# A transformer-style block on one core: prologue rebuilt, block 1's scores on TensorE, one schedule for all blocks

## The chip, the cores and the metric

The kernel runs on one NeuronCore of a Trainium2 chip. The metric is the device time of one execution in microseconds (us), as the median of several runs. TensorE is called PE, VectorE DVE, ScalarE ACT, GpSimd POOL, and SyncE SP, as in the profile; SP and ACT issue DMAs here. A core has 128 SBUF partitions.

## What is computed

8192 tokens of 512 features, in 16 slices of 512 tokens that attend within themselves in a special way (the reshape makes keys of the queries, and the softmax runs over tokens), then a projection, a LayerNorm, an FFN of width 2048 and a second LayerNorm:

```python
q = x @ Wq.T + _pe(S, D)[:, None, None, :]
q5 = jnp.swapaxes(q.reshape(H, Wd, S, NH, depth), 2, 3)
k_t = jnp.swapaxes(q5, 3, 4)
bmm_qk = jnp.einsum('hwink,hwijm->hwinm', q5 * scale, k_t)
qk = jax.nn.softmax(bmm_qk, axis=-1)
qk = jnp.einsum('hwink,hwijm->hwinm', qk, k_t)
attn_weights = jax.nn.softmax(qk, axis=-1)
out = jnp.einsum('hwijk,hwikn->hwijn', attn_weights, q5)
attn_out = out.reshape(S, H, Wd, NH * depth) @ Wfc.T
o1 = _ln(x + attn_out, g1, be1)
ffn = jax.nn.relu(o1 @ W1.T + b1) @ W2.T + b2
return _ln(o1 + ffn, g2, be2)
```

The einsums sum over an index of their own for the keys, so the first attention needs only the sum of a key over its features: a score per token and head, x times the row sums of Wq (`wr_c`), 8 per token. A softmax over the 512 tokens of a block weighs x, the weighted x goes through Wq, and one row per head goes through W_fc, whose columns are summed over the heads (`wfcF`).

## The kernel before

16 blocks (`NB`) of 512 tokens. A block is `xb` of 128 partitions by 4 x 512 in one of two slots. Its FFN goes in 16 steps j (`NJ`) of 128 hidden features. In step j PE runs `ffn1` for step j + 1 (12 matmuls into `hps`, line 885) and `ffn2` for step j (12 matmuls into `acc`, lines 897, 898, 902). Precision comes from splitting operands in a high and a low f16 part: o1 as `oT` high and low, W1 as `w1hi` and `w1lo`, W2 as `w2hi` and `w2lo`, the hidden part as `hhi` and `hlo`. The attention of block b + 1 is woven into block b's steps: `weighted_x`, `project_q` and `project_out` on PE; on DVE `scores` (32 instructions of a block, line 453), `scores_max`, `scores_shift`, `e_parts`, `xbar_out`, `head_rows`, `add_attention`, `stats`, `layer_norm1` and `o1_low`; on ACT `hidden`, the copies and exponentials. The high and low part of o1 are in `gz`, in the memory of `xp`, and two transposing DMAs on SP (`turn`, line 210) carry them to `oT`.

All order is written by hand: each engine has its own queue, in which instructions stand in program order, and semaphores between them. An instruction that waits holds back all behind it on its engine. Block 0 differs from the others. It has its own step function on DVE (`first_block_steps`), in which block 1's attention lags by three to four steps of j and block 2's scores come late; PE has the same lag.

The prologue before the first `ffn1` does, for block 0, what the loop does for the others, and splits the weights. PE transposes x of block 0 (line 918) and computes its scores with `wr_c` (line 924); for the later blocks DVE computes them with `wrB`, the row sums spread over all partitions by PE (`spread_wr`, line 910) and copied by ACT (`copy_wr`). The scores' maximum over partitions is an all-reduce on POOL (`token_max`, line 256). W_fc's sums over heads are one DVE reduction with a strided view (line 658) and a copy. x is split in three bf16 parts: ACT copies the first (`x_part1`), DVE subtracts (`x_rest`), ACT copies the second (`x_part2`), DVE subtracts again (`x_part3`).

The scales of the splits are powers of two from bounds. ACT squares W1 and W2 by quarters with a sum per partition (`sum_squares`, line 360), DVE does W2's last quarter, POOL all-reduces the sums (lines 269, 275) and takes roots as powers (lines 272, 277), and DVE makes the power of two (`power_of_two`, lines 607 to 613) and the constants `c1` and `c2`. W1 as it is loaded lies in the memory in which `w2` is made, so a part of W2 can be written only when the quarters of W1 that lie there are split: `W1_PLACE` says where quarters lie, and `high_w2` and `low_w2` wait for two quarters of W1 at a time.

## Time and profile before

| | us |
|---|---|
| Three runs, median | 1507.57 |
| Lowest, highest | 1506.16, 1508.91 |
| Profiled execution | 1505.79 |
| Its span | 1504.0 |
| PE busy in it | 1414.6 (94%) |
| DVE busy | 1037.4 (69%) |
| ACT busy | 502.9 (33%) |
| POOL busy | 78.0 (5%) |

The span runs from the first to the last instruction that the profiler shows; the execution's time has 1.8 more around it. Busy shares are means over the whole span. The waits of PE and the rows of the timeline tell more about a single stretch.

### The profile page before, as it was taken

To read this page: it belongs to the slowest core of one execution; us is meant where nothing else is said; L and a number is where in the kernel's file an instruction comes from. 1 tells how busy PE (TensorE), PEld (TensorE's weight loads), DVE (VectorE), ACT (ScalarE), POOL (GpSimd) and SP (SyncE) were. 2 spreads that over 40 slices of the span, in tenths; PEclk is the share of its full clock that TensorE was granted. 3 is DMA by queue.
4 is the path that set the end of the run, shared out by engine and by line. 5 is a ranking of instruction groups with operands and counts; after the bars stand their busy time and mean duration, and the time that the engine had idled before them with its cause. 6 is when DMAs were issued, how large, how long until landed. Compare 5 with 4: busy or idle time off the path is not lost.

```text
span 1504.0 us, 21957 instructions
## 1 busy us (share of the span) xinstructions
PE 1414.6 (94%) x8116; PEld 668.9 (44%) x8116; DVE 1037.4 (69%) x2222; ACT 502.9 (33%) x630; POOL 78.0 (5%) x98
## 2 busy tenths in 40 slices
PE   4379799999999999999999999999999999999996
PEld 3134344444444444444444444444444444444442
DVE  6587877677777767777776777777677767754424
ACT  5353323323333332423333232333324233342331
POOL 0110000000000000000000000000000000000001
PEclk7589999999999999999999999999999999999998
DMA  9210201111020101102010110202011020100100
GB/s 350 61 59 1 59 24 42 24 59 30 29 59 29 47 14 59 29 29 60 29 48 12 59 30 29 59 29 57 4 59 29 29 60 29 26 3 29 29 29 28
DMA packets 79443, 66.60 MB, mean 44 GB/s; under 512 B 67808, under 2 KB 68064, under 8 KB 75360
## 3 DMA queue, kind: packets, MB, share of 16 engines
q1 hardware_dynamic: 78176, 63.45, 14.0%
q10 hardware_dynamic: 1152, 1.59, 0.4%
q8 instruction: 76, 1.25, 0.3%
q14 instruction: 39, 0.32, 0.1%
HBM read 31.47 MB, written 16.78 MB: 32 GB/s over the span
## 4 chain that ended last, share of the span: by engine, by line
PE 89%; DVE 3%; issue 2%; ACT 1%; POOL 0%; DVEq 0%; POOLq 0%
PE hps L885 43%; PE acc L897 14%; PE acc L898 14%; PE acc L902 14%; PE aux L843 1%; PE aux L863 1%; DVE scr L453 1%; PE aux L874 1%; DVE w L626 0%; DVE w1lo L620 0%; PE aux L866 0%; ACT w L375 0%; DVE cc L701 0%; DVE y L813 0%; PE aux L848 0%
## 5 line engine op out<-in xcount | busy, mean ns | idle before, releaser
L885 PE MATMUL hps<-oT,w1hi 128*128 128x512 f16 x2048 | 613.1, 381 | 34.6 <-DMA oT<-xp 26.3
L342 ACT ACTIVATE hhi<-hps,b1S,cc 128x512 f16<-128x512 f32 x256 | 199.0, 777 | 906.2 <-PE hps L885 906.2
L571 DVE TENSOR_TENSOR hlo<-hf,hhi 128x512 f16<-128x512 f32 x256 | 176.7, 691 | 359.9 <-ACT hf L346 359.9
L897 PE MATMUL acc<-w,hhi 128*128 128x512 f16 x1020 | 388.5, 381 | 15.5 <-DVE w L626 8.5
L885 PE MATMUL hps<-oT,w1lo 128*128 128x512 f16 x1024 | 389.2, 380 | 0.0
L898 PE MATMUL acc<-w,hhi 128*128 128x512 f16 x1020 | 388.5, 381 | 0.0
L885 PEld LDWEIGHTS hps<-oT,w1hi 128*128 128x128 f16 x2048 | 200.2, 98 | 272.0 <-DMA oT<-xp 27.4
L453 DVE SCALAR_TENSOR_TENSOR scr<-xb,wrB 128x512 f32<-128x512 f32 x480 | 305.7, 684 | 0.0
L902 PE MATMUL acc<-w,hlo 128*128 128x512 f16 x1020 | 263.3, 381 | 3.2 <-DVE hlo L571 3.2
L346 ACT ACTIVATE hf<-hps,b1S,cc 128x512 f32<-128x512 f32 x256 | 196.9, 769 | 0.0
L897 PEld LDWEIGHTS acc<-w,hhi 128*128 128x128 f16 x1020 | 99.8, 98 | 136.7 <-DVE w L626 9.1
L885 PEld LDWEIGHTS hps<-oT,w1lo 128*128 128x128 f16 x1024 | 100.5, 98 | 131.0 <-issue 11.7
L902 PEld LDWEIGHTS acc<-w,hlo 128*128 128x128 f16 x1020 | 100.0, 98 | 125.1 <-DVE hlo L571 4.2
L898 PEld LDWEIGHTS acc<-w,hhi 128*128 128x128 f16 x1020 | 100.0, 98 | 120.4 <-issue 6.3
L595 DVE SCALAR_TENSOR_TENSOR y<-acc,cc,o1b 128x512 f32<-128x512 f32 x60 | 40.9, 744 | 34.2 <-PE acc L902 34.2
L262 POOL TENSOR_SCALAR var_eps<-mv 128x4 f32<-128x4 f32 x31 | 11.3, 366 | 769.4 <-DVE mv L548 632.5
L558 DVE SCALAR_TENSOR_TENSOR yz<-yz,rstd,be1B 128x512 f32<-128x512 f32 x64 | 43.7, 745 | 4.1 <-POOL rstd L264 4.1
L256 POOL PARTITION_ALL_REDUCE mxB<-rmx x16 | 18.4, 1147 | 540.4 <-issue 540.4
L553 DVE SCALAR_TENSOR_TENSOR yz<-yz,mv,g1B 128x512 f32<-128x512 f32 x64 | 43.7, 745 | 0.0
L563 DVE SCALAR_TENSOR_TENSOR xp<-yz,sc,xp 128x2048 f16<-128x2048 f32 x16 | 37.6, 2350 | 8.2 <-ACT xp L333 8.2
L582 DVE SCALAR_TENSOR_TENSOR y<-y,mv,g2B 128x512 f32<-128x512 f32 x60 | 42.2, 744 | 0.0
L586 DVE SCALAR_TENSOR_TENSOR y<-y,rstd,be2B 128x512 f32<-128x512 f32 x60 | 42.2, 744 | 0.0
(130 smaller groups left out, 781.8 us busy)
## 6 DMA issues: line engine op xcount, KB each, us to landing
xb<-in_x SPq DMA_DIRECT2D x16, 1024.0 KB, 5.0
out_y<-y SPq DMA_DIRECT2D x15, 1024.0 KB, 4.5
w<-in_w1T SPq DMA_DIRECT2D x4, 1024.0 KB, 19.9
y<-in_w2T SPq DMA_DIRECT2D x2, 1024.0 KB, 9.6
o1b<-in_w2T SPq DMA_DIRECT2D x2, 1024.0 KB, 15.6
peb<-in_pe_parts SPq DMA_DIRECT2D x16, 96.0 KB, 5.7
w1lo<-in_wqT SPq DMA_DIRECT2D x1, 1024.0 KB, 6.2
w1lo<-in_wfc SPq DMA_DIRECT2D x1, 1024.0 KB, 13.6
```

Of the source, the lines that this page charges most:

```text
L342: act.activation(hhi[:, s], hps[s][:, :], ACT.Relu, bias=b1S[:, j:j + 1], scale=c1).then_inc(hhi_ready, 1)
L346: act.activation(hf[:, s], hps[s][:, :], ACT.Relu, bias=b1S[:, j:j + 1], scale=c1).then_inc(hf_ready, 1)
L453: dve.scalar_tensor_tensor(scr[:, i % 2], xb[:, slot, t], 1.0, wrB[:, h], ALU.mult, ALU.mult, accum_out=rr[:, t, h:h + 1]).then_inc(r_read ...
L553: dve.scalar_tensor_tensor(yz[:, t], yz[:, t], mv[:, 0, t, 0:1], g1B[:, :], ALU.subtract, ALU.mult).then_inc(zg_ready, 1)
L558: dve.scalar_tensor_tensor(yz[:, t], yz[:, t], rstd[:, 0, t:t + 1], be1B[:, :], ALU.mult, ALU.add).then_inc(z_ready, 1)
L571: dve.tensor_tensor(hlo[:, s], hf[:, s], hhi[:, s], ALU.subtract).then_inc(hlo_ready, 1)
L582: dve.scalar_tensor_tensor(y2[:, t], y2[:, t], mv[:, 1, t, 0:1], g2B[:, :], ALU.subtract, ALU.mult).then_inc(z2g_ready, 1)
L586: dve.scalar_tensor_tensor(y2[:, t], y2[:, t], rstd[:, 1, t:t + 1], be2B[:, :], ALU.mult, ALU.add).then_inc(out_ready, 1)
L885: mm = te.matmul(hps[s][:, :].rearrange("p (t k) -> p t k", t=NT), w[:, c, cols_], oT[:, slot, o, :, c], start=(k == 0), stop=(k == 3 * NC ...
L897: te.matmul(acc[t][:, :], hhi[:, s, tok], w2hi[:, j], start=(j == 0), stop=False)
L898: te.matmul(acc[t][:, :], hhi[:, s, tok], w2lo[:, j], start=False, stop=False)
L902: mm = te.matmul(acc[t][:, :], hlo[:, s, tok], w2hi[:, j], start=False, stop=(j == NJ - 1))
```

## The change

Only the prologue, block 0 and the names around them change; the steps of the later blocks keep their order.

- SP loads x of block 0 ahead of Wq, and takes the three rows b2, g2 and be2 over from ACT, as its last loads. x of block 2 is loaded as soon as block 1's scores are done.
- Block 0's first part of x isn't copied: it is a view on the upper 16 bits of each f32 (`x_top0`). DVE subtracts it, ACT copies the second part, and the second subtraction is POOL's.
- W_fc's sums are POOL's: four additions, of 1024, 512, and twice 256 elements per partition.
- Block 0's maximum over partitions: PE transposes `rmx`, DVE reduces it on 8 partitions (`topmax`) and multiplies it into a diagonal (`topdiag`), and a matmul with ones writes it to `acc[2]`, from which `scores_shift` reads. The sums of squares go over partitions through a matmul with ones, too; ACT squares W2's last quarter. POOL's three reductions before `token_max(1)` go.
- `add_attention(0)` and `stats` stand ahead of the scale's chain, `low_w1(0)` behind o1's split, which goes by halves on ACT and DVE.
- Block 1's scores: PE transposes x (16 matmuls) before `ffn1(0)` and multiplies with `wr_c` between `ffn1(0)` and `ffn1(1)`. DVE's 32 instructions for them go.
- `w2` is laid out by quarters, so that each quarter lies where the same quarter of W1 was, and `high_w2(q)` and `low_w2(q)` wait for `w1lo_ready` q + 1. The quarters 1 to 3 of both are spread over steps 0 to 8.
- `first_block_steps` goes. Block 0 runs the other blocks' schedule, with its own table of scores for block 2.

```diff
-        w2 = sb("w2", [P, 2, NJ, D], f16)
-        w2hi, w2lo = w2[:, 0], w2[:, 1]
+        w2 = sb("w2", [P, 4, 2, 4, D], f16)
...
-        W1_PLACE = (0, 2, 1, 3)
+        x_top0 = xb[:, 0].rearrange("p t f -> p (t f)").bitcast(bf16).rearrange("p (t f) -> p t f", t=NT)[:, :, 1::2]
+        xT1_st = xb[:, 0]
...
+            load_x(0, 0)
             sp.dma_start(wqT_st, wqT.rearrange("(c p) n -> p c n", p=P)).then_inc(dma_wqT, 16)
-            load_x(0, 0)
...
             turn(0, 0)
+            sp.wait_ge(r1_done, 1)
+            load_x(2, 0)
             sp.wait_ge(w2hi_ready, 1)
             sp.wait_ge(w2lo_ready, 1)
             sp.dma_start(w2_split_st[3], w2_v[3]).then_inc(dma_w2_again, 16)
-            next_x(2, 0)
...
-            token_max(0)
-            pool.wait_ge(squares_ready, 1)
-            pool.partition_all_reduce(norm2[:, 0:2], sq[:, 0:2], P, RADD).then_inc(norm2_ready, 1)
-            pool.wait_ge(norm2_ready, 1)
+            pool.wait_ge(x2_ready, 1)
+            pool.wait_ge(d1_ready, 1)
+            pool.tensor_tensor(xp[:, 2], yz[:, :, :], xp[:, 1], ALU.subtract).then_inc(x3_ready, 1)
+            pool.wait_ge(dma_wfc, 16)
+            pool.tensor_tensor(wfc_st[:, :, 0:256], wfc_st[:, :, 0:256], wfc_st[:, :, 256:512], ALU.add).then_inc(wfcF_ready, 1)
+            pool.wait_ge(wfcF_ready, 1)
+            pool.tensor_tensor(wfc_st[:, :, 0:128], wfc_st[:, :, 0:128], wfc_st[:, :, 128:256], ALU.add).then_inc(wfcF_ready, 1)
+            pool.wait_ge(wfcF_ready, 2)
+            for a in range(2):
+                pool.tensor_tensor(wfcF[:, :, a], wfc_st[:, :, 0:64], wfc_st[:, :, 64:128], ALU.add).then_inc(wfcF_ready, 1)
+            pool.wait_ge(norm2_ready, 2)
...
+            dve.wait_ge(rmxT_done, 1)
+            dve.tensor_reduce(topmax[:, :], acc[3][0:NH, 0:P], AX.X, ALU.max).then_inc(topmax_ready, 1)
+            dve.wait_ge(topmax_ready, 1)
+            dve.tensor_scalar(topdiag[:, :], masks_sb[0:NH, 0:NH], topmax[:, :], None, ALU.mult).then_inc(topdiag_ready, 1)
+            dve.wait_ge(wq_split, 2)
+            dve.tensor_copy(wqp[:, 1], wqT_st).then_inc(wq_split, 1)
+            scores_shift(0, acc[2][:, 0:NH])
...
-            R_NEXT_FIRST = {9: (0, 2), 10: (2, 8), 11: (8, 10), 13: (10, 14), 14: (14, 20), 15: (20, 32)}
+            R_NEXT_FIRST = {1: (0, 1), 2: (1, 3), 3: (3, 4), 4: (4, 10), 5: (10, 12), 6: (12, 16), 7: (16, 18), 8: (18, 22),
+                            9: (22, 24), 10: (24, 26), 12: (26, 28), 13: (28, 30), 14: (30, 32)}
+            LOW_W1_AT = {1: 1, 5: 2, 7: 3}
+            LOW_W2_AT = {2: 1, 6: 2, 8: 3}
...
-            first_block_steps()
+            block_steps(0, 0, True, True)
...
             ffn1(0, 0, 0)
+            te.wait_ge(xT1_ready, NC)
+            te.wait_ge(norm2_ready, 2)
+            for t in range(NT):
+                for c in range(NC):
+                    k = 400 + t * NH
+                    mm = te.matmul(aux[1][:, k:k + NH], xT1_st[:, c, t * P:(t + 1) * P], wr_c[:, c],
+                                   start=(c == 0), stop=(c == NC - 1))
+            mm.then_inc(r1_done, 1)
...
-                    if front and j == (8 if first else 5):
+                    if front and j == 5:
                         weighted_x(n)
```

The queue of DVE in the prologue, from the scores' maximum to `xbar_out`, before (`rp`, `rmx` are the scores with positions and their maximum, `ee`, `ep` the exponentials, `xs` the weighted x; line 658 is W_fc's reduction):

```order
L463 TENSOR_REDUCE rmx<-rp 128x8
L649 CAST masks_b<-masks_sb 128x256
L470 TENSOR_TENSOR rs<-rp,mxB 128x32
L652 TENSOR_REDUCE gmax<-g1B 128x1
L491 TENSOR_TENSOR ee<-ee,ep 128x32
L493 CAST ep<-ee 128x4x8
L495 TENSOR_TENSOR ep<-ee,ep 128x4x8
L654 SCALAR_TENSOR_TENSOR scr,norm<-be1B 128x512
L658 TENSOR_REDUCE scr<-w1lo 128x4x64
L661 COPY scr<-scr 128x4x64
L502 TENSOR_REDUCE xs<-aux 128x48
```

The same place after the change (lines 667 and 669 make `topmax` and `topdiag`):

```order
L484 TENSOR_REDUCE rmx<-rp 128x8
L667 TENSOR_REDUCE topmax<-acc 8x1
L669 TENSOR_SCALAR topdiag<-masks_sb,topmax 8x8
L671 CAST wqp<-w1lo 128x2048
L491 TENSOR_TENSOR rs<-rp,acc 128x32
L511 TENSOR_TENSOR ee<-ee,ep 128x32
L513 CAST ep<-ee 128x4x8
L515 TENSOR_TENSOR ep<-ee,ep 128x4x8
L675 TENSOR_TENSOR wqp<-w1lo,wqp 128x2048
L677 TENSOR_REDUCE gmax<-g1B 128x1
L522 TENSOR_REDUCE xs<-aux 128x48
```

W_fc's sums have left the queue, two steps on Wq's parts have come in from ahead of it, and the maximum takes two short steps.

POOL's queue up to the addition that writes `o1b`, before (an ISA row that writes nothing changes POOL's program):

```order
L256 ISA
L256 ISA mxB<-rmx 128x8
L269 ISA norm<-sq 128x2
L272 ISA
L272 TENSOR_TENSOR norm<-norm,half 128x3
L262 TENSOR_SCALAR var_eps<-mv 128x4
L264 TENSOR_TENSOR rstd<-var_eps,half 128x4
L275 ISA
L275 ISA norm<-sq 128x1
L277 ISA
L277 TENSOR_TENSOR norm<-norm,half 128x1
L282 TENSOR_TENSOR o1b<-yz,b2B 128x2048
```

And after:

```order
L278 ISA
L278 TENSOR_TENSOR xp<-yz,xp 128x2048
L280 TENSOR_TENSOR w1lo<-w1lo 128x4x256
L282 TENSOR_TENSOR w1lo<-w1lo 128x4x128
L285 TENSOR_TENSOR scr<-w1lo 128x4x64 x2
L288 TENSOR_TENSOR norm<-norm,half 128x3
L271 TENSOR_SCALAR var_eps<-mv 128x4
L273 TENSOR_TENSOR rstd<-var_eps,half 128x4
L291 TENSOR_TENSOR norm<-norm,half 128x1
L296 TENSOR_TENSOR o1b<-yz,b2B 128x2048
```

Three reductions with their changes of program are gone, five elementwise additions and subtractions stand in front.

DVE's queue at the end of block 0, before (`hlo` is a step's low hidden part, line 453 block 2's scores, line 595 `add_ffn`):

```order
L576 TENSOR_TENSOR o1b<-yz,b2B 128x2048
L453 SCALAR_TENSOR_TENSOR scr,rr<-xb,wrB 128x512 x18
L595 SCALAR_TENSOR_TENSOR y<-acc,cc,o1b 128x512 x4
L571 TENSOR_TENSOR hlo<-hf,hhi 128x512
```

After:

```order
L596 TENSOR_TENSOR o1b<-yz,b2B 128x2048
L591 TENSOR_TENSOR hlo<-hf,hhi 128x512
L474 SCALAR_TENSOR_TENSOR scr,rr<-xb,wrB 128x512 x2
L615 SCALAR_TENSOR_TENSOR y<-acc,cc,o1b 128x512 x4
L591 TENSOR_TENSOR hlo<-hf,hhi 128x512
```

Of 18 scores ahead of `add_ffn` two are left there; the others stand in earlier steps.

## Rows read from the trace of the kernel before

**Rows 1.** The page: busy times by engine; DVE's scores, busy, mean ns, idle before.

```profile
PE 1414.6 (94%) x8116; PEld 668.9 (44%) x8116; DVE 1037.4 (69%) x2222; ACT 502.9 (33%) x630; POOL 78.0 (5%) x98
...
L453 DVE SCALAR_TENSOR_TENSOR scr<-xb,wrB 128x512 f32<-128x512 f32 x480 | 305.7, 684 | 0.0
```

**Rows 2.** Waits of PE from 60 to 200: total, times, longest in us.

```profile
PE hps L885 <- DMA oT<-xp: 26.3, 1, 26.3
PE acc L897 <- DVE w L626: 8.5, 2, 8.0
PE acc L897 <- DVE y L595: 6.0, 1, 6.0
```

**Rows 3.** Timeline, PE and DVE: start, duration (us), engine, line, work, [idle before <-releaser].

```profile
68.48 1.04 PE L885 MATMUL hps<-oT,w1hi 128*128 128x512 f16 x2 [26.28 <-DMA oT<-xp]
83.90 0.61 PE L897 MATMUL acc<-w,hhi 128*128 128x512 f16 x1 [7.98 <-DVE w L626]
272.08 2.73 DVE L595 SCALAR_TENSOR_TENSOR y<-acc,cc,o1b 128x512 f32<-128x512 f32 x4 [2.40 <-PE acc L902]
358.73 2.73 DVE L595 SCALAR_TENSOR_TENSOR y<-acc,cc,o1b 128x512 f32<-128x512 f32 x4 [2.40 <-PE acc L902]
```

**Rows 4.** Stretches: us, busy PE, PEld, DVE, ACT, POOL (count), granted clock, DMA, GB/s.

```profile
14.80:19.00 4.20, 4.13 (x34) 4.16 (x35) 4.17 (x4) 1.91 (x1) 0.00 (x0) 0.90 0.98 336
83.90:90.00 6.10, 6.10 (x15) 2.19 (x16) 6.05 (x18) 3.70 (x3) 0.00 (x0) 0.52 0.74 279
183.00:186.00 3.00, 0.00 (x0) 0.00 (x0) 3.00 (x11) 2.99 (x3) 0.00 (x0) 0.90 0.00 0
```

**Rows 5.** Timeline, start of the prologue: Wq's row sums, x transposed, block 0's scores.

```profile
6.93 2.29 DVE L633 TENSOR_REDUCE wr_c<-w1lo 128x32 f32<-128x2048 f32 x1 [2.78 <-DMA w1lo<-in_wqT]
...
10.44 3.65 PE L918 MATMUL acc<-masks_sb,xb 128*128 128x128 f32 x16 [10.44 <-DMA peb<-in_pe_parts]
...
14.87 4.00 PE L924 MATMUL aux<-wr_c,w1hi 128*128 128x8 f32 x32 [0.78 <-ACT w1hi L352]
```

**Rows 6.** Timeline: the maximum per partition, POOL's all-reduce, its first power.

```profile
20.68 0.20 DVE L463 TENSOR_REDUCE rmx<-rp 128x8 f32<-128x32 f32 x1
...
27.43 0.39 POOL L256 PARTITION_ALL_REDUCE mxB<-rmx  x1 [26.45 <-issue]
...
43.28 0.90 POOL L272 TENSOR_TENSOR norm<-norm,half 128x3 f32<-128x3 f32 x1 [7.37 <-issue]
```

**Rows 7.** POOL's line 262 (min/median/max ns); timeline where POOL and DVE meet.

```profile
L262 POOL TENSOR_SCALAR var_eps<-mv x31: 228/249/2121, 52.2 to 1418.3; 128x4 f32<-128x4 f32 x31
...
51.88 2.32 DVE L620 SCALAR_TENSOR_TENSOR w1lo<-w,sc,w1hi 128x2048 f16<-128x2048 f32 x1
...
74.50 4.49 POOL L282 TENSOR_TENSOR o1b<-yz,b2B 128x2048 f32<-128x2048 f32 x1
...
75.67 3.34 DVE L701 TENSOR_TENSOR cc<-isc 128x1 f32<-128x1 f32 x1
```

**Rows 8.** Timeline, middle of the prologue.

```profile
29.72 3.70 DVE L658 TENSOR_REDUCE scr<-w1lo 128x256 f32<-128x2048 f32 x1
...
33.66 0.30 DVE L502 TENSOR_REDUCE xs<-aux 128x48 f32<-128x144 f32 x1
...
35.45 1.90 ACT L360 ACTIVATE hf<-y 128x2048 bf16<-128x2048 f32 x1
...
38.01 0.60 ACT L364 ACTIVATE wrB<-acc 128x512 f32<-128x512 f32 x1 [0.57 <-PE acc L910]
```

**Rows 9.** Timeline, end of the prologue.

```profile
46.77 2.48 DVE L539 TENSOR_TENSOR yz<-xb,aux 128x512 f32<-128x512 f32 x4
...
54.12 2.73 DVE L553 SCALAR_TENSOR_TENSOR yz<-yz,mv,g1B 128x512 f32<-128x512 f32 x4
...
59.53 2.00 ACT L333 ACTIVATE xp<-yz,sc 128x2048 f16<-128x2048 f32 x1 [5.01 <-DVE yz L558]
...
61.56 4.67 SPq L210 DMA_TRANSPOSE oT<-xp  x2
```

More of the change, by code:

```diff
@@ L766, in block_steps @@
                         hidden_low(NJ * b + j + 1, (j + 1) % 2)
-                    if j == 0:
+                    if first:
+                        if j in LOW_W1_AT:
+                            low_w1(LOW_W1_AT[j])
+                        if j in LOW_W2_AT:
+                            low_w2(LOW_W2_AT[j])
+                    if j == 0 and not first:
                         if front:
@@ L770, in block_steps @@
                         stats(b - 1, 1, y2, y2_ready, bn2_ready, mv2_ready)
[L771 removed]
+                    if j == 4 and not first:
                         ln2(b - 1, (0, 1))
[L773 removed]
+                    if j == 5 and not first:
                         ln2(b - 1, (2, 3))
@@ L842, in weighted_x @@
                             w = (NP - g) * NH
-                            te.matmul(aux[0][:, c * W:c * W + w], xp[:, g, t, c * P:(c + 1) * P],
+                            part = xp[:, g, t] if g or not isinstance(n, int) or n > 0 else x_top0[:, t]
+                            te.matmul(aux[0][:, c * W:c * W + w], part[:, c * P:(c + 1) * P],
                                       ep[:, t, 0:NP - g].rearrange("p g h -> p (g h)"),
@@ L926, in _ @@
             mm.then_inc(r0_done, 1)
-            for h in range(4):
-                spread_wr(h)
+            spread_wr(0)
+            spread_wr(1)
+            te.wait_ge(rmx_ready, 1)
+            te.transpose(acc[3][0:NH, 0:P], rmx[:, :], ident).then_inc(rmxT_done, 1)
+            spread_wr(2)
+            te.wait_ge(topdiag_ready, 1)
+            te.matmul(acc[2][:, 0:NH], masks_sb[0:NH, P:2 * P], topdiag[:, :],
+                      start=True, stop=True).then_inc(mx_ready, 1)
+            spread_wr(3)
             te.wait_ge(masks_ready, 1)
             weighted_x(0)
-            te.wait_ge(wfcF_ready, 2)
+            te.wait_ge(wfcF_ready, 4)
             for c in range(NC):
```

299 lines of the change are left out of this document (134 added, 165 removed).

## The prediction

> **What bounds the kernel now.** I read the page's busy line first: TensorE is busy for 94% of the span [rows 1], so what can be gained is its idle time and its slow time. The list of what PE waited for from 60 to 200 us says where the idle time lies [rows 2]: 26.3 us before the first FFN matmul, 8.0 in one piece for the first quarter of W2's low part, 6.0 at the end of block 0 for VectorE's `add_ffn`. Four rows of the timeline give the marks [rows 3]: the first `ffn1` starts at 68.48, the first `ffn2` at 83.90; the marks of the next two blocks' `add_ffn` are 86.65 apart (358.73 - 272.08), and none of these waits recurs. 86.65 holds 384 FFN matmuls of 0.216 (82.9) and 3.7 of attention matmuls. An undisturbed run from the first `ffn2` to the mark at 272.08 would be two such blocks less the two `ffn1` (24 matmuls, 5.18) that lie ahead of it: 168.1. The trace has 188.2 (272.08 - 83.90), so blocks 0 and 1 lose **20.1**. Beyond waits this is the clock: granted 0.52 of full from 83.90 to 90.00, so near 1.2 of 2.4 GHz for almost 6 us, a loss of 2.9, and it falls again in the 6.0 wait (mean 0.90 from 183 to 186) [rows 4]. The gain thus has three sections: start to first `ffn1`, first `ffn1` to first `ffn2`, and block 0. The later blocks and the tail stay as they are.
>
> **Start to first `ffn1`.** I follow the new queues with the old durations. In the old order wqT lands at 6.9 and x with its position rows at 10.44 [rows 5]; both are 1 MB in one queue, so swapped they come at about 7.4 and 10.5. The 16 transposes of x (3.65) end at 11.1, Wq's sums (2.3) at 12.8, block 0's scores on PE (4.0) [rows 5] at 16.9, 2.0 earlier; their maximum per partition is there at 17.4, against 20.9, since two 2048-element VectorE steps no longer stand ahead of it.
>
 The new early queue has no all-reduce: a matmul transposes, VectorE reduces and spreads on a diagonal, a matmul with ones broadcasts. No row shows this path; of its five small steps and two `spread_wr` ahead of it on PE (0.9 each, as four of the 16 transposes) I take 3.0, between 1.5 and 4, nearest to those two spreads and five steps of 0.2. The maximum is there at 20.4.
>
> New on POOL are `xp[:,2] = yz - xp[:,1]` with 2048 elements and W_fc's sums of 1024, 512, 256 and 256. POOL's only such row takes 4.49 for 2048 [rows 7]: 4.5, and another 4.5. In [rows 7] a VectorE TENSOR_TENSOR on one element, issued at 75.67 while that addition ran, took 3.34 and ended with it, and a POOL step with a median of 0.25 took 2.12 when it met VectorE's two-input step at 51.88. So the two exclude each other when both read two operands. The Trainium skill has this in "SBUF — State Buffer", section "Who interferes with whom": a VectorE instruction with two SBUF inputs, or one in a two-port mode such as a cast, contends with a GpSimd one that reads SBUF, and the second to come waits for the whole of the first. By that rule, with which the trace agrees, it speaks against handing this work to POOL, and the sum is the one below; were they independent, it would be that of rival (a).
>
> In turns: VectorE's second step on wqp (2.3, as the one of 2048 in rows 7) and POOL's 4.5 both become ready near 13.9, so both are over by 20.7 in either order. The second cast of wqp ends at 21.9, the exponentials at 22.5, the two subtractions of `e_parts` wait for POOL's first and second sum (2.25 and 1.15) and end at 25.8, the last subtraction of wqp at 28.7 behind the third, `gmax` at 29.4. So `xbar_out(0)` starts at **29.4, against 33.66** [rows 8]. The 3.70 of W_fc's reduction is gone from VectorE, and POOL's sums end at 29.3, in time for PE.
>
> From `xbar_out` to the end of the next copy of a spread W_r the old trace takes 4.95 (33.66 to 38.61) [rows 8]: 34.4. ScalarE now holds `copy_wr(4)` ahead of W_fc's copy (0.6) and W1's last sum of squares (1.9 [rows 8], with its readout some 2.1), a new wait, on which `norm2` and, queued behind it, `add_attention(0)` depend: squares at 37.1, one matmul and two small steps, `add_attention(0)` at **37.9, against 46.77** [rows 9]. `project_out` is hidden behind that square. POOL's switch of 7.4 is off the path, and its power step hides under the statistics.
>
> `add_attention` and statistics take 5.1 as before (46.77 to 51.88), to 43.0. `low_w1(0)` stood next and moves behind; the scale's chain of ten instructions near 0.19 moves in, 1.9, and POOL's variance and power (0.25 and 0.9) exclude its two-input steps: 1.0 more, 46.0 against 54.12 for LayerNorm [rows 9], which takes 5.4: 51.4. The high part goes by halves, so 1.05 instead of 2.0 follows: 52.5 against 61.5. ScalarE is hardly ahead: from 37.1 its three copies wait for PE's spreads to 41.4, two squares, W1's high part (2.0) and a square end at 49.7, and the first half is ready at 50.1. The transposing DMAs start with the high part and last 6.9 to the first matmul (61.56 to 68.48) [rows 9], which I keep; the low half, ready 1.2 instead of 2.4 after the high one, buys nothing. First `ffn1` at **59.4, against 68.48: 9.1**.
>
> **First `ffn1` to first `ffn2`.** Before 15.4: 7.4 for two `ffn1` (5.18 at full clock) and 8.0 waiting [rows 3]. Now 4.7 (ten matmuls at 0.43, two at 0.22), block 1's scores on PE with 4.0, and 2.6. W2's last square ends at 54.6, its scale follows `low_w1(0)` at about 57 with no switch of POOL, `c2` again waits for POOL's o1b addition (to 61.4), and W2's first low quarter is there at 63.8, long before PE asks. The clock is the open term: in the same scores at 14.87 its mean is 0.90 [rows 4], so it fell within them. If so here, the second `ffn1` starts at half as the old first one did (7.4 for 5.18, a loss of 2.3); if not, 0. I take 1.9, the same operation being the nearest row. Sum 13.3, first `ffn2` at 72.7 against 83.90: **2.1** more, 11.2 in all.
>
> **Block 0.** VectorE sheds 32 scores of 0.64 (305.7 for 480 [rows 1]), 20.4, among them the twelve of block 2 that stood ahead of `add_ffn(0)`, since the rest move up; so the 6.0 wait and both stretches of low clock go. With the new queues walked step by step, the splits of W1 and W2 reach PE 3 to 14 us ahead of use. One thing stays: block 1's all-reduce and then its variance cost POOL two switches. The first (6.5) ends before step 2; the second (7.4 and 1.2 for variance and power) stands between statistics and the second half of LayerNorm 1 in step 11, VectorE waits there, and `hidden_low(13)` is queued behind it. PE then waits 1.2 in step 13 and 0.5 in step 15. Excess **1.7 in place of 20.1: 18.4**. Bounds: 0, and 8 where those waits come in one piece and the clock falls with them (2.9 of loss from 83.90 on).
>
> **Sum.** 9.1 + 2.1 + 18.4 = 29.6. The profiled execution took 1505.79 (its span 1504.0 and 1.8 around it): 1476.2. The median of the three runs, 1507.57, is 1.8 above it: **1478.0**.
>
> **Rivals.** (a) POOL's new additions don't hold VectorE up: `e_parts` ends at 22.3, `xbar_out` starts at 25.3 and all behind it comes 4.1 earlier; with no fall of the clock in the scores another 1.9: 1472 to 1474. For it: no row has a cast or a reader of PSUM beside such an addition. Against: the 3.34 of [rows 7]. (b) POOL gets all five additions through while VectorE's wqp step waits: 9.0 from 13.9 on, `xbar_out` 3 later, and block 0 with up to 5 more: 1481 to 1487. For it: both requests come within some 0.2 of each other. Against: POOL's step at 52.2 got its turn after one instruction. (c) ScalarE's chain ends last before `ffn1`: it is 0.4 from it, and each 1 us by which a square waits for its transfer moves the end by up to 1; 3 late gives 1481. (d) The change only moves the gap: VectorE and ScalarE wait for each other in turn over the splits in steps 1 to 8, and block 0 keeps 12 or more of its 20.1: 1488 to 1500. Against: the steps above leave 3 us. (e) Slower than before, by the clock. Each us of dense matmuls at half speed loses 0.5; if the sparse scores leave the clock low, the gain is eaten once 60 us more run at half, and the whole of block 0 at half gives 1478 + 42 = 1520. For it: 0.52 over 6 us of dense matmuls [rows 4]. Against: 86.65 for the blocks after it is their time at full clock, so it rose again each time.
>
> **Chances.** Forecast (1474 to 1481) 0.50, (a) 0.17, (b) and (c) 0.22, (d) 0.07, (e) 0.03, no change 0.01. The range 1470 to 1487 holds the first three and leaves out 0.11. 0.2% is 3 us, about what a measurement of this kernel can tell from no change: faster 0.96, same 0.01, slower 0.03.
>
> **What would show it.** In the profile after: x transposed from 7.4; POOL's subtraction over by 21, and a VectorE two-input step or cast of 2 us more than before beside it; `xs` at 29.4; `yz<-xb,aux` at 37.9; the transposing DMAs issued at 52.5; the first `hps` matmul at 59.4; the first `acc<-w,hhi` at 72.7, with the clock near half in the `ffn1` before it; POOL's `var_eps` of block 1 some 7.5 after its statistics; block 1's first `y<-acc` at 242.5 and not 272.08. The forecast is wrong if `xs` starts before 27 or after 32, or if PE waits for over 4 us in all in block 0.

## The result, and the profile after

The changed kernel takes **1467.24 us** (median of 4 runs, 1467.03 to 1468.27), the kernel before in the same comparison 1508.24: a ratio of 0.973, with a 95% interval of 0.9717 to 0.9742. The profiled execution took 1467.03, its span is 1465.2. That is 38.8 us less of span than before (1504.0), where 29.6 were forecast, and 1467.24 lies below the range of 1470 to 1487.

The page of the changed kernel, busy line, against [rows 1]:

```profile
PE 1418.6 (97%) x8171; PEld 678.2 (46%) x8171; DVE 1014.8 (69%) x2152; ACT 505.0 (34%) x636; POOL 86.1 (6%) x100
```

The waits of PE in the changed kernel from 40 to 200 us, against [rows 2] (total, times, longest):

```profile
PE aux L943 <- ACT hf L371: 10.0, 1, 10.0
PE hps L868 <- DMA oT<-xp: 5.9, 1, 5.9
PE acc L885 <- DVE hlo L591: 1.8, 2, 1.2
```

The 8.0 for W2's low part and the 6.0 for `add_ffn` are gone. What block 0 keeps is 1.8, two waits for `hidden_low`. The marks, against [rows 3], in the timeline of the changed kernel:

```profile
59.37 1.03 PE L868 MATMUL hps<-oT,w1hi 128*128 128x512 f16 x2 [5.90 <-DMA oT<-xp]
...
72.14 0.38 PE L880 MATMUL acc<-w,hhi 128*128 128x512 f16 x1
...
155.92 2.72 DVE L615 SCALAR_TENSOR_TENSOR y<-acc,cc,o1b 128x512 f32<-128x512 f32 x4
242.56 2.72 DVE L615 SCALAR_TENSOR_TENSOR y<-acc,cc,o1b 128x512 f32<-128x512 f32 x4 [2.40 <-PE acc L885]
329.20 2.73 DVE L615 SCALAR_TENSOR_TENSOR y<-acc,cc,o1b 128x512 f32<-128x512 f32 x4 [2.40 <-PE acc L885]
```

All three marks of the forecast stand: 59.37 for 59.4, 72.14 for 72.7, and 242.56 for 242.5 at the end of block 1. Up to there the change saves 272.08 - 242.56 = 29.5. The other 9.3 of the 38.8 lie behind it, where the forecast had nothing. Three more marks of the kernel **before**:

```profile
446.82 2.73 DVE L595 SCALAR_TENSOR_TENSOR y<-acc,cc,o1b 128x512 f32<-128x512 f32 x4 [2.40 <-PE acc L902]
...
533.47 2.73 DVE L595 SCALAR_TENSOR_TENSOR y<-acc,cc,o1b 128x512 f32<-128x512 f32 x4 [2.40 <-PE acc L902]
...
621.42 2.73 DVE L595 SCALAR_TENSOR_TENSOR y<-acc,cc,o1b 128x512 f32<-128x512 f32 x4 [2.40 <-PE acc L902]
```

Together with the 272.08 and 358.73 of [rows 3] the intervals are 86.65, **88.09**, 86.65, **87.95**: every second block is longer. The loop's body holds two blocks, so the longer ones hold the jump back, of which there are six. The changed kernel has no such alternation:

```profile
415.92 2.72 DVE L615 SCALAR_TENSOR_TENSOR y<-acc,cc,o1b 128x512 f32<-128x512 f32 x4 [2.40 <-PE acc L885]
...
502.57 2.73 DVE L615 SCALAR_TENSOR_TENSOR y<-acc,cc,o1b 128x512 f32<-128x512 f32 x4 [2.40 <-PE acc L885]
```

From 329.20 on that is 86.72 and 86.65, and so it goes on. What stands at the jump in the kernel before, from the list of PE's waits from 200 us on, where it is the only entry:

```profile
PE hps L885 <- issue: 8.1, 6, 1.6
```

and from its timeline (PE) around one of the six:

```profile
361.18 0.60 PE L885 MATMUL hps<-oT,w1hi 128*128 128x512 f16 x2
...
362.49 0.38 PE L885 MATMUL hps<-oT,w1hi 128*128 128x512 f16 x1
364.08 0.38 PE L885 MATMUL hps<-oT,w1hi 128*128 128x512 f16 x1 [1.21 <-issue]
```

The jump lies right ahead of 361.18. Behind it PE runs seven matmuls, stops in the middle of an `ffn1` though nothing that the profile shows is missing, and goes on 2.9 us after the first of the seven. From 361 to 364 the DMA view has two packets, both of instructions, one of 16 KB and one of 8; that of 16 KB (packets, MB, share):

```profile
q8 instruction: 1, 0.02, 2.0%
```

### The profile page after: what moved, and what is told of

Read it like the earlier page. It is cut to its first block, busy times and chain, and to the rows that moved or that the text cites. A ratio compares the mean times of both kernels' runs of the same rounds, so it can differ in the third digit from the quotient of the medians.

```text
span 1465.2 us, 22007 instructions
## 1 busy us (share of the span) xinstructions
PE 1418.6 (97%) x8171; PEld 678.2 (46%) x8171; DVE 1014.8 (69%) x2152; ACT 505.0 (34%) x636; POOL 86.1 (6%) x100
## 4 chain that ended last, share of the span: by engine, by line
PE 94%; DVE 3%; DMA 1%; issue 1%; ACT 0%; SPq 0%; POOL 0%; DVEq 0%; POOLq 0%
PE hps L868 45%; PE acc L885 15%; PE acc L880 15%; PE acc L881 15%; PE aux L846 1%; PE aux L826 1%; PE aux L857 1%; DMA w1lo<-in_wqT 1%; PE aux L907 0%; DMA oT<-xp 0%; PE aux L849 0%; DVE yz L578 0%; DVE yz L559 0%; DVE scr L474 0%; PE aux L952 0%
## 5 line engine op out<-in xcount | busy, mean ns | idle before, releaser
L474 DVE SCALAR_TENSOR_TENSOR scr<-xb,wrB 128x512 f32<-128x512 f32 x448 | 286.5, 685 | 0.0
L559 DVE TENSOR_TENSOR yz<-xb,aux 128x512 f32<-128x512 f32 x64 | 39.7, 682 | 0.5
```

Of the source, the lines that this page charges most:

```text
L474: dve.scalar_tensor_tensor(scr[:, i % 2], xb[:, slot, t], 1.0, wrB[:, h], ALU.mult, ALU.mult, accum_out=rr[:, t, h:h + 1]).then_inc(r_read ...
```

## What was tested

Rival R: the schedule of the changed kernel (queues of DVE, ACT, SP, fewer semaphores) took the time away. Further runs price the steps of the forecast. In the expectations, "block 1's mark" is the `y<-acc` at 155.92, with which block 0 ends; small or 512-column matmuls whose result nobody reads are called fillers below.

### The place of the loop in PE's code

**b_pad14**, the kernel before, with fillers ahead of the first `ffn1`:

```diff
+            for _ in range(14):
+                te.matmul(aux[1][:, 440:448], masks_b[:, 0], masks_b[:, 0, 0:8],
+                          start=True, stop=True)
             te.wait_ge(dma_oT, 32)
```

> The kernel before, with 14 small matmuls (128x8, into unused columns of aux) added on PE ahead of the first ffn1, where PE waits 26.3 us anyway. They do no work that is used; they only move the loop's first instruction on by 14 matmuls. Theory T (the place of the loop in PE's code): in the kernel before PE runs dry 8 to 9 matmuls after each jump back, for 1.2 us, since the next piece of its code is fetched only after the jump; with 14 matmuls ahead of it the loop starts behind that border, the six idles go, every block takes 86.65 us and the time falls by 8.5 to 9.5, to about 1498 to 1499. Rival R (the 9.3 us by which the loops shrank come from what the change does to the schedule, the semaphores or the queues of DVE, ACT, SP and POOL): nothing in those is touched here, so the time stays at 1507 to 1508 and each second block stays at 88.0 to 88.4 us.

1497.54 us against 1508.14 for the kernel before beside it, ratio 0.9931 (0.9914 to 0.9948). PE's list of waits from 200 us on is empty, and block marks (DVE's timeline) stand 2 x 86.65 apart over the first jump:

```profile
271.60 2.73 DVE L595 SCALAR_TENSOR_TENSOR y<-acc,cc,o1b 128x512 f32<-128x512 f32 x4 [2.39 <-PE acc L902]
...
444.89 2.73 DVE L595 SCALAR_TENSOR_TENSOR y<-acc,cc,o1b 128x512 f32<-128x512 f32 x4 [2.40 <-PE acc L902]
```

Fourteen matmuls of work that is thrown away made the kernel before 10.6 us faster. R says 1507 to 1508 and falls.

**b_pad5**, the same with `range(5)`.

> The kernel before, with 5 such matmuls added in the same place. T: the border now comes 5 matmuls sooner after the jump, so PE has 5 x 0.216 = 1.1 us less to do while the next piece comes in, and the six idles grow from 1.2 to 2.3 us: the time rises by 6.5 us, to about 1514. R: no change, 1507 to 1508. If the idle moves ahead without growing, T has the wrong mechanism.

1519.01 us, ratio 1.0076 (1.005 to 1.0102), slower by more than expected; the runs scatter from 1512.43 to 1523.57, and the profiled one took 1513.63. PE's waits from 200 us on, and its timeline at the same jump:

```profile
PE hps L885 <- issue: 14.0, 6, 2.8
...
358.43 0.60 PE L885 MATMUL hps<-oT,w1hi 128*128 128x512 f16 x2
361.87 0.38 PE L885 MATMUL hps<-oT,w1lo 128*128 128x512 f16 x1 [2.84 <-issue]
...
363.33 0.63 PE L885 MATMUL hps<-oT,w1lo 128*128 128x512 f16 x1
```

Two matmuls behind the jump instead of seven, so the border has moved by exactly the five that were put ahead of it. The idle is 2.84 us here and 2.3 on the mean of the six jumps, as expected. The 0.63 at 363.33 in place of 0.38 shows what the expectation left out: 1.5 us behind this idle the clock is at half, and it is at half behind three of the six. From the mark at the end of block 1 (269.13) to the end this kernel takes 19.9 us more than b_pad14, 14.0 of them idle at the jumps.

**a_pad73**, the changed kernel with 73 such fillers in PE's 10.0 us of idle, which brings its loop to the same place in a piece as before.

> The changed kernel, with 73 small matmuls (128x8, unused columns of aux) added on PE in its 10.0 us of idle ahead of the sum of the W2 squares, which brings the loop to the same place in its 16 KB piece of code as in the kernel before. T: the idles after each jump back come back, every second block takes 88.0 to 88.4 us again and the time rises by 8 to 9.5, to 1475.5 to 1477. R: no change, 1467. Both: block 1 still begins at 155.9 within 0.5 (the 73 matmuls may warm the clock for the first ffn1, which would bring it forward).

1475.34 us, 8.1 above the changed kernel; the profiled run took 1478.30. The idle is back, 10.1 us in seven entries, at the first jump behind seven matmuls again (timeline of PE):

```profile
332.63 0.38 PE L868 MATMUL hps<-oT,w1hi 128*128 128x512 f16 x1
334.59 0.38 PE L868 MATMUL hps<-oT,w1hi 128*128 128x512 f16 x1 [1.58 <-issue]
```

T is shown in both directions: the loss can be taken out of the kernel before and put into the changed one, and only PE's queue is touched. From the mark at the end of block 1 to the end of the span the kernel before takes 1231.9, the changed one 1222.6, b_pad14 1222.8, b_pad5 1242.7 and a_pad73 1234.2.

The Trainium skill says in "Runtime: NRT & Kernel Launch", section "Instruction fetch mechanics", that code is refilled in blocks of 16 KiB, and that a taken branch to a target outside the window forces a fetch before execution can continue. The trace agrees on the block (the packet of 16 KB) and on a stall. It differs on the place: PE ran seven matmuls, or two, behind the jump and stopped at the next border. As measured, a jump costs the time to the matmul behind that border (2.9 and 3.4 us at the first jumps shown) less what PE can still run from the piece it lands in.

### The parts of the change

**a_dve_scores**: block 1's scores on DVE in block 0, and with them block 0's old schedule. It has its own step function again, with block 1's attention some three steps later, the quarters of W1 and W2 in other steps, and most of block 2's scores late, twelve of them right ahead of `add_ffn(0)`.

```diff
-            mm.then_inc(r1_done, 1)          # the 32 fp32 matmuls on PE, and x^T for block 1
...
+                    if j < 6:
+                        scores(1, 1, R_FIRST[j], R_FIRST[j + 1])
...
-            block_steps(0, 0, True, True)
+            first_block_steps()
...
-                    if front and j == 5:
+                    if front and j == (8 if first else 5):
                         weighted_x(n)
```

> The changed kernel with one part undone: block 1's scores are computed on DVE during block 0 again (32 operations of 0.7 us in the first six steps, and block 1's attention three steps later, as before), and not on PE; the load of block 2's x goes back behind them. Theory of the prediction (DVE, not PE, set block 0: the scores cost PE waits of 18.4 us net in it): ahead of the first ffn2 PE saves the 3.8 us of the scores and 1.5 to 1.9 of low clock, then block 0 takes 18 us more: block 1's mark moves from 155.9 to 168 to 170, and the time to 1479.5 to 1482. Rival: with W2 by quarters and c2 early, DVE has less to do in block 0 than before and takes the scores in its stride: mark under 162, time under 1474.

1502.65 us, ratio 0.9965 (0.9955 to 0.9975), over 20 more than expected; the profiled run took 1508.77. A wait of PE in block 0, and the timeline (block 0's end, and the first jump):

```profile
PE acc L916 <- DVE y L612: 6.3, 1, 6.3
...
170.93 2.73 DVE L612 SCALAR_TENSOR_TENSOR y<-acc,cc,o1b 128x512 f32<-128x512 f32 x4
...
345.66 0.39 PE L904 MATMUL hps<-oT,w1hi 128*128 128x512 f16 x1
348.96 0.61 PE L904 MATMUL hps<-oT,w1hi 128*128 128x512 f16 x1 [2.91 <-issue]
```

Block 0's end came near what was expected, at 170.93 for 168 to 170. The first `ffn2` starts at 65.15, 7.0 sooner than in the changed kernel, and from there to the end of block 0 it takes 105.8 us for 83.8, 22.0 more. The 6.3 of waiting for `y` is part of it and comes with the old schedule, since block 2's scores stand ahead of `add_ffn(0)`; what the move of the scores is worth by itself was not measured. The rest is T once more, unasked for: with the scores' matmuls gone from PE's code, the loop came to lie one matmul before a border, the worst place of those measured: 16.1 us of idle under "issue" in the six jumps, and half the clock behind each. From the end of block 1 (256.35) to the end of the span it takes 28.0 us more than the changed kernel (1507.0 - 256.35 against 1465.2 - 242.56). So the time says 35 for this part, its mark at the end of block 0 15.0.

**a_poolmax**, one part undone: block 0's maximum over partitions by POOL.

```diff
-            te.transpose(acc[3][0:NH, 0:P], rmx[:, :], ident).then_inc(rmxT_done, 1)
...
-            scores_shift(0, acc[2][:, 0:NH])
+            scores_shift(0, mxB[:, :])
...
+            token_max(0)
             pool.wait_ge(norm2_ready, 2)
```

> The changed kernel with one part undone: block 0's maximum over partitions is taken by POOL's all-reduce again, behind its four sums for W_fc, in place of the transpose, the reduction and the matmul on PE and DVE (2.7 us from rmx to rs). Theory (the maximum on PE takes 6.75 us of POOL's program change and POOL's queue off the chain that ends in the first ffn1): POOL is free at 28.5, the all-reduce shows at 28.5 + 6.75 = 35.2, rs at 35.7 instead of 25.35, and all that follows to the first ffn1 comes 10 us later, since ACT's squares stand behind the exponentials in ACT's queue: block 1's mark at 166, time 1477. Rival (the chain over the squares of W2 on ACT, which are 3 to 4 us behind the hidden slack of PE, is the bound, and POOL's change of program starts with the wait and is over by then): mark at 158 to 161, time 1469 to 1472.

1475.91 us; block 0 ends at 163.30, 7.4 later. Timeline of POOL and DVE:

```profile
32.91 0.39 POOL L265 PARTITION_ALL_REDUCE mxB<-rmx  x1 [6.88 <-issue]
...
33.33 0.19 DVE L492 TENSOR_TENSOR rs<-rp,mxB 128x32 f32<-128x32 f32 x1 [8.57 <-POOL mxB L265]
```

POOL's change of program takes 6.88, and `rs` comes at 33.33 instead of 25.35: 8.0 later, and nearly all of it arrives. The expectation had 10: it read the 2.46 of POOL's last two sums as one each, when the row holds both, and so had POOL free at 28.5 and not at 26.0.

**a_nosums**, without POOL's sums over W_fc; one addition of 4 columns stands in their place, so the kernel leaves the sums out and its attention output is not the reference's.

```diff
-            pool.tensor_tensor(wfc_st[:, :, 0:256], wfc_st[:, :, 0:256], wfc_st[:, :, 256:512], ALU.add)...
...
+            pool.tensor_tensor(scr[:, 1, 0:4], wfc_st[:, 0, 0:4], wfc_st[:, 0, 4:8], ALU.add).then_inc(wfcF_ready, 4)
```

> The changed kernel without POOL's four sums over W_fc (16.86 to 28.5 in the profile of the changed kernel): one addition of 4 columns stands in their place, so W_fc's sums are left out and the attention's output is not the reference's. Prices the mutual exclusion of POOL and DVE. Theory (DVE's subtraction takes 4.33 us in place of 2.28 only because it waits for the end of POOL's sum): it takes 2.3 us and ends at 20.3, before the scores of block 0 are done (21.2), so rmx starts at 21.4 in place of 22.48 and rs at 24.2 in place of 25.35; the cast before it keeps its 3.9 us, since x3 runs on POOL until 16.9. Block 1's mark: 154.8 in place of 155.9, the time 1466.1. Rival (the durations come from memory traffic of the DMAs of these microseconds): the subtraction keeps its 4.3 us and the time stays at 1467.2.

1466.95 us, 0.3 below the changed kernel, which these runs can't tell from none. Timeline of DVE and PE:

```profile
14.32 4.10 DVE L655 CAST wqp<-w1lo 128x2048 bf16<-128x2048 f32 x1
18.46 2.29 DVE L657 TENSOR_TENSOR w1lo<-w1lo,wqp 128x2048 f32<-128x2048 f32 x1
...
21.31 1.95 PE L889 MATMUL hps<-masks_sb,wr_c 128*128 128x128 f32 x8
23.05 0.42 PE L909 MATMUL acc<-masks_sb,rmx 128*8 128x128 f32 x1
```

The subtraction takes 2.29 instead of 4.33, so its excess is POOL's sum and no DMA traffic; the cast beside x3 keeps its 4.1. `rmx` gains 0.8 (21.72) and loses most of it again on PE, where two `spread_wr` at half clock stand ahead of the transpose until 23.05; `rs` comes 0.25 sooner, and `xs` too (29.10 for 29.35). So the turns of DVE with POOL's sums cost the path 0.25. Block 0 ends at 155.17, 0.75 sooner; the rest of that may come from the transposes, which here take 1.5 us less to the first `ffn1` (last section).

**a_warmx**, with fillers ahead of block 0's scores.

```diff
+            te.wait_ge(masks_ready, 1)
+            for _ in range(20):
+                te.matmul(hps[1][:, 0:256], masks_b[:, 0], masks_b[:, :, :].rearrange("p a n -> p (a n)"), ...)
             te.wait_ge(wrc_ready, 1)
```

> The changed kernel with 20 matmuls of 256 columns (results unused) in PE's idle between the transposes of x (10.2) and the scores of block 0 (14.21). Theory (the scores take 7.00 us since they run at half the clock; and what they lose is hidden, because DVE's subtraction ends at 22.3 whatever PE does): the scores take 4.0 and end at 18.2, rmx starts at 22.4 as before, and the time stays at 1467.2 within 0.3. Rival (the scores' end at 21.2 is on the path, and the 3 us come back): rmx at 19.5 and the time 1464.3.

1467.06 us, no change. Timeline of PE and DVE:

```profile
14.71 3.74 PE L910 MATMUL aux<-wr_c,w1hi 128*128 128x8 f32 x32 [0.93 <-DVE wr_c L657]
...
22.88 0.18 DVE L481 TENSOR_TENSOR rp<-aux,peR 128x32 f32<-128x32 f32 x1
```

The scores take 3.74 in place of 7.00, and DVE takes the result up 4.4 us later, when it is done with wqp. `rs` is at 25.35, as in the changed kernel. The two causes hide each other; taking either away alone brings next to nothing. Both at once wasn't tried.

### The clock ahead of block 0, and a faster version

**a_warm**, fillers of 512 columns on both sides of the sum of the W2 squares.

```diff
+            for _ in range(34):
+                te.matmul(hps[1][:, :], masks_b[:, 0], wqp[:, 0, 0, :], start=True, stop=True)
             te.wait_ge(w2_squares, 4)
             te.wait_ge(y_ready, NT)
             te.matmul(aux[0][:, 0:4], ...).then_inc(sums_w2, 1)
+            for _ in range(18):
+                te.matmul(hps[1][:, :], masks_b[:, 0], wqp[:, 0, 0, :], start=True, stop=True)
```

> The changed kernel, with 34 matmuls (128x512, into the unused hps) in PE's idle of 10.0 us ahead of the sum of the W2 squares and 18 more behind it, in the idle of 5.9 us. Their results are not used; they only keep TensorE at work ahead of the first ffn1. Prices the clock alone. Theory (the low clock that PE's idle brings): the first ffn1 runs at the full clock, 2.6 us instead of 5.0, block 1's scores still take 3.8, the second ffn1 2.6 instead of 4.1; the first ffn2 starts 3.9 us sooner than at 72.14, at 68.2, and the time falls by 3.9 to 1463.3 (a further 1.2 us if the piece of PE's code no longer comes in beside the transposes, as with the 73 small matmuls, where the first ffn1 began at 58.14). Rival: what follows in block 0 (the second quarter's W1 and W2 parts on ACT and DVE, POOL's maximum) is on time only because PE is late, and takes the gain back: under 1.5 us.

1463.03 us, ratio to the kernel before 0.971 (0.9692 to 0.9728). The first `ffn1` starts at 58.53, the first `ffn2` at 67.20, and block 0 ends at 150.81, 5.1 earlier: by the marks the expectation with its extra 1.2, by the medians 4.2.

**a_early**, block 1's scores ahead of the first `ffn1`:

```diff
-            te.wait_ge(dma_oT, 32)
-            te.wait_ge(w1lo_ready, 1)
-            ffn1(0, 0, 0)
             te.wait_ge(xT1_ready, NC)
...
             mm.then_inc(r1_done, 1)
+            te.wait_ge(dma_oT, 32)
+            te.wait_ge(w1lo_ready, 1)
+            ffn1(0, 0, 0)
```

> The changed kernel, with the 32 fp32 matmuls of block 1's scores moved from behind the first ffn1 to ahead of it, into PE's idle of 5.9 us before it (53.5 to 59.4). Prices the scores where they stand. Theory of the prediction (they cost their own 3.8 us and pull the clock down for the next ones): the scores start at 54.8, when ACT has put the last part of x^T away, take between 3.8 us (full clock) and 7.0 us (half), so the first ffn1 starts between 59.4 and 62.0 at full clock and takes 2.6 to 3.5 us instead of 5.0; the first ffn2 starts at 65 to 67.5 instead of 72.1, and block 1's mark moves from 155.9 to 149 to 151.5: total 1461 to 1463. Rival: the lower half of W2's first quarter (ready at 61.96) and ACT, whose hidden parts take 1.5 us, hold ffn2 anyway, or the clock falls all the same at 128 fp32 passes: gain under 2 us.

**a_early_warm**, the same with fillers, 34 ahead of the sum and 5 behind it.

> The changed kernel, with block 1's scores ahead of the first ffn1 (as in a_early), 34 matmuls of 512 columns (results unused) in the idle ahead of the sum of the W2 squares and 5 behind it. In a_early the scores ran at half the clock (7.00 us) and held the first ffn1 to 61.90. Theory: at the full clock they take 3.8 (55.0 to 58.9), the first ffn1 runs 58.9 to 61.5, the second to 64.1, and the first ffn2 starts at 64.1 to 64.5 instead of 72.14: the time is 1459 to 1460. It would then be faster than both kernels. Rival: the lower half of W2's first quarter (61.96) with the hidden parts, or the later quarters, or POOL's maximum for block 1 hold block 0: gain under 5, 1462 or more.

a_early: 1464.71 us for the expected 1461 to 1463; the scores took 7.00 from 55.05 on, the first `ffn1` started at 61.90 and still ran at half, first `ffn2` at 69.53. a_early_warm: 1463.04, first `ffn2` at 67.31. It missed its 64.1: the scores took 4.28, the clock fell at their end, with only 0.46 us of idle ahead of them, and the first `ffn1` ran at half again up to 64.40. In a_early a gain of 2.6 at the first `ffn2` shrank to 0.9 at block 0's end (155.01): the two waits for `hidden_low` had become one of 2.0, and the clock fell behind it (0.96 on the mean from 110 to 155, for 1.00 in the changed kernel).

**a_best** puts the copies of x^T ahead of ACT's last square, 34 fillers ahead of the scores, the sum into their middle, one filler behind each eight passes and three more behind the last; on DVE `low_w2(0)` goes ahead of `c2`. **a_best2** has 45 fillers in place of 34:

```diff
-            squares_w2(3)
             for c in range(NC):
                 act.wait_ge(xT1_done, c + 1)
...
+            squares_w2(3)
...
-            te.wait_ge(w2_squares, 4)
             te.wait_ge(y_ready, NT)
-            te.matmul(aux[0][:, 0:4], ...)
+            for _ in range(45):
+                te.matmul(hps[1][:, :], masks_b[:, 0], wqp[:, 0, 0, :], start=True, stop=True)
+            te.wait_ge(xT1_ready, NC)
...
+                te.matmul(hps[1][:, :], masks_b[:, 0], wqp[:, 0, 0, :], start=True, stop=True)
+                if t == 1:
+                    te.wait_ge(w2_squares, 4)
+                    te.matmul(aux[0][:, 0:4], ...)
```

> The changed kernel, put together by what a_early, a_warm and a_early_warm showed: ACT's copies of x^T for block 1 ahead of the squares of W2's last quarter; block 1's scores on PE from 52.9 on, with the sum of the W2 squares in their middle and a 512-column matmul (results unused) behind each group of eight passes; 34 such matmuls ahead of them and 3 behind; c2 behind the lower half of W2's first quarter on DVE. Theory: the scores and the sum are over at 57.5 to 58, the first ffn1 starts at 58.1 to 58.5 when the transposes have landed, runs at full clock, 2.6 us, and the second at once behind it: the first ffn2 starts at 63.3 to 63.7 instead of 67.2 (a_warm), block 1's mark moves from 150.8 to 147.1 to 147.5, the time is 1459.3 to 1460. Rival 1: the clock falls behind the fp32 passes all the same (in a_early_warm the first ffn1 took 5 us behind them): first ffn2 at 66, 1462. Rival 2: the lower half of W2, whose scale now comes 1.1 us later and stands behind POOL's o1b, holds ffn2 to 65 or more.

> As a_best, with 45 of the 512-column matmuls ahead of block 1's scores in place of 34. In a_best they ended at 50.9, PE stood idle for 2.33 us, and the clock fell 1.3 us into the scores (at 54.4) and stayed at half until 64.6. Theory (the idle ahead of the scores brings the fall): without it the scores and the sum run from 53.3 to 58.1 at full clock, both first ffn1 at 2.6 us, the first ffn2 starts at 63.5 to 64.5: block 1's mark at 147.2 to 148.2, the time 1459.5 to 1460.5. Rival (the passes of the scores themselves bring the fall, as they did in a_early_warm with only 0.5 us of idle ahead of them): the first ffn1 again takes near 5 us, the time stays at 1463 to 1464, and a_warm, which has the scores behind an ffn1 at full clock, remains the fastest.

a_best: 1464.00 us for the expected 1459.3 to 1460. Its fillers ended at 50.9, PE stood for 2.33 us, and the scores went to half speed. a_best2: **1460.28 us**, ratio to the kernel before 0.9707 (0.9694 to 0.9721), the lowest time of all. First `ffn2` at 65.22, block 0's end at 148.80, 7.1 earlier than in the changed kernel; expected were 63.5 to 64.5 and 147.2 to 148.2. The stretches with the clock (the number behind the five engines), first a_warm's, then a_best's, then a_best2's:

```profile
58.00:62.00 4.00, 3.47 (x21) 2.15 (x21) 4.00 (x2) 1.25 (x2) 2.36 (x1) 1.00 0.00 0
```

```profile
55.00:58.00 3.00, 3.00 (x16) 2.91 (x16) 0.65 (x5) 0.13 (x2) 1.18 (x2) 0.50 0.97 189
```

```profile
55.00:58.00 3.00, 3.00 (x26) 2.67 (x26) 0.99 (x7) 0.79 (x3) 1.99 (x2) 0.91 0.98 189
58.00:62.00 4.00, 4.00 (x14) 1.51 (x13) 2.53 (x1) 1.34 (x1) 3.03 (x1) 0.64 0.73 274
```

Without the idle ahead of them the scores keep the full clock up to about 57.5, so that idle brought a_best's early fall. But the clock still falls behind them: it is granted at 0.64 from 58 to 62, where the first `ffn1` runs, as the rival of the expectation had it in part. What brings this second fall stays open. The last fillers hold the first `ffn1` to 59.23. The interval of a_best2's ratio lies within that of a_warm, and the kernel before took 1504.25 beside the one and 1507.70 beside the other, so only the marks (148.80 and 150.81) rank the two.

## Why the prediction was right or wrong, point by point

**The step that failed** is "The later blocks and the tail stay as they are". It rested on one interval, 358.73 - 272.08 = 86.65, which happens to be one without a jump back; the sentence of rival (e) that 86.65 is the time of the blocks after it was false for every second of them. The next interval, and the entry of 8.1 us under "issue" in the list of waits from 200 us on, were there to be read in the kernel before. The loop moved with the PE code ahead of it, as it does with every edit of the prologue. Its price: 9.3 us of span, which is all of the 9.2 between 1476.2 and the 1467.03 measured. A padded kernel before, without the loss, takes 1497.54; against that the change is worth 30.3 (29.2 by the spans, 1494.4 and 1465.2), where 29.6 were forecast.

**The sum of the three sections held, its terms only in part.** By the marks: 9.1 for 9.1 up to the first `ffn1`; 15.42 - 12.77 = 2.65 for 2.1 from there to the first `ffn2`; and from there to the end of block 1, 188.18 - 170.42 = 17.8 for 18.4. That the first came out to the tenth is luck: inside it several terms were off and cancelled. The timeline of the changed kernel's prologue, against [rows 5 to 9]:

```profile
14.07 3.92 DVE L659 CAST wqp<-w1lo 128x2048 bf16<-128x2048 f32 x1
...
14.21 7.00 PE L907 MATMUL aux<-wr_c,w1hi 128*128 128x8 f32 x32 [3.96 <-DVE wr_c L657]
...
16.86 3.33 POOL L280 TENSOR_TENSOR w1lo<-w1lo 128x1024 f32<-128x1024 f32 x1
...
18.02 4.33 DVE L661 TENSOR_TENSOR w1lo<-w1lo,wqp 128x2048 f32<-128x2048 f32 x1
...
22.48 0.21 DVE L484 TENSOR_REDUCE rmx<-rp 128x8 f32<-128x32 f32 x1
...
25.35 0.17 DVE L491 TENSOR_TENSOR rs<-rp,acc 128x32 f32<-128x32 f32 x1
...
29.35 0.30 DVE L522 TENSOR_REDUCE xs<-aux 128x48 f32<-128x144 f32 x1
...
37.62 2.48 DVE L559 TENSOR_TENSOR yz<-xb,aux 128x512 f32<-128x512 f32 x4
...
44.37 2.73 DVE L573 SCALAR_TENSOR_TENSOR yz<-yz,mv,g1B 128x512 f32<-128x512 f32 x4
...
50.96 4.40 SPq L218 DMA_TRANSPOSE oT<-xp  x2
```

- *Scores, 4.0 on PE:* 7.00, since PE had just stood for 3.96 and the clock was 0.50 for their whole length. They also started 1.4 late, at 14.21 for 12.8, as Wq landed at 11.86 for 10.5. The clock is what the same text called the open term elsewhere; here it didn't ask for it.
- *Turns of POOL and DVE:* right as a mechanism, wrong in its list. Not only the subtraction but the cast ahead of it waited (3.92; it takes 1.21 at 24.22). The sum had this cast over by the time that POOL asked, at 13.9. But POOL's subtraction started at 12.85 and Wq's sums ended only at 14.1, so the cast met it. DVE so reached `rp` at 22.27 and `rmx` at 22.48 for 17.4, and PE's lateness was covered (a_warmx).
- *`e_parts` waiting for POOL until 25.8:* the sums took 9.0 instead of 4.5, in turns with wqp's steps, and were over at 26.0, just as `e_parts` began; it waited for nothing and ended at 26.6. The misses cancel, and `xs` is at 29.35 for 29.4.
- *Maximum over partitions, 3.0:* 2.9 from `rmx` to `rs`, and a_poolmax gives back 8.0 without it. Right.
- *`add_attention` at 37.9:* 37.62. *LayerNorm at 46.0:* 44.37. The scale's chain took 1.6 from 42.73 on, for 1.9 and 1.0 of meeting POOL's variance and power, which ran beside it (0.24 and 1.04) and held nothing up.
- *Transposes, 6.9:* 8.4 (50.96 to 59.37), which ate that gain. The last section has what stood beside it. Second cancellation.

**First `ffn1` to first `ffn2`.** The scores took 3.8 and the clock was granted at 0.96 for them, 0.50 behind them. The second `ffn1` took 4.1, a loss of 1.5 for the 1.9 taken: the mean of [rows 4] was the right row. Stretches of the changed kernel (columns as in [rows 4]):

```profile
14.20:21.20 7.00, 7.00 (x33) 7.00 (x34) 6.97 (x2) 2.00 (x2) 6.92 (x3) 0.50 1.05 387
59.40:64.40 5.00, 5.00 (x13) 1.94 (x14) 2.56 (x2) 0.00 (x0) 0.28 (x1) 0.51 0.00 0
64.40:68.00 3.60, 3.60 (x33) 3.60 (x32) 0.00 (x0) 1.45 (x2) 0.00 (x0) 0.96 0.01 2
68.00:70.00 2.00, 2.00 (x6) 0.74 (x7) 1.00 (x3) 0.00 (x0) 0.00 (x0) 0.50 0.34 74
```

a_warm shows that the low clock ahead of the first `ffn2` cost 4.1 (67.20 against 72.14, less the 0.84 by which the first `ffn1` came sooner), and that the scores don't always bring the fall: behind an `ffn1` at full clock they left it at 1.00, and behind 0.46 us of idle in a_early_warm they didn't.

**Block 0.** PE waited 1.2 and 0.6 for 1.2 and 0.5, where and for what the forecast said. a_dve_scores gives the scores' move from DVE to PE together with the new schedule 15.0, net of the scores' cost on PE: 22.0 behind the first `ffn2` less 7.0 ahead of it. The forecast named both, and no run parts them.

**Rivals.** (a) had the nearest time (1472 to 1474, still 5 above), by luck and for the wrong reason: POOL and DVE do take turns. (b) didn't happen: DVE got its turn after each POOL instruction. (c) didn't happen, though it was close: ScalarE stood for 0.18 us for `yz` ahead of the second half of the high part. (d) and (e) didn't happen.

## What to carry to other kernels

Where a loop's body holds several blocks, compare at least one interval more than it has blocks, never one pair of marks, and read the "issue" entries of the waits: a loop that starts shortly before the border of a 16 KB piece of its engine's code pays at every jump, and a few unused instructions ahead of it, 14 here, cure it. Since any edit ahead of the loop moves it, an edit's worth is read from marks ahead of and behind the loop, or beside a padded twin, and not from the total alone. Where dense matmuls follow an idle PE, matmuls that nobody reads, without a gap to the real ones, are worth their place: 4.2 us here by the medians (a_warm).
